# GpSimd's memset between gathers: 448 columns behind every third in place of 32 behind every second

**Profile.** The page is one execution under the profiler, slowest core; times in us unless marked ns, Lnnn a source line. Parts: engine busy times, 40 slices in busy tenths (PEclk is TensorE's granted clock), DMA queues, the critical chain, the costliest instruction groups (busy, mean ns, idle before and its releaser), DMA issues.

```text
span 441.3 us, 11174 instructions
## 1 busy us (share of the span) xinstructions
PE 356.8 (81%) x3670; PEld 291.1 (66%) x3670; DVE 326.9 (74%) x811; ACT 246.3 (56%) x552; POOL 259.4 (59%) x287
## 2 busy tenths in 40 slices
PE   5934295589999999999999999994399967977346
PEld 3322163578888999999999999954266554655224
DVE  2799997699998776777777777712698948948841
ACT  3477285488896778666666677763174513513100
POOL 0086103866666665555555557128888888888840
PEclk9987555599999999999999999998599997986687
DMA  7999883357877865666666656465324334334321
GB/s 235 277 223 303 298 282 98 98 147 202 188 182 220 230 180 166 180 179 181 178 179 181 179 159 198 128 199 185 105 85 120 103 112 120 100 114 121 111 79 48
DMA packets 53738, 73.64 MB, mean 167 GB/s; under 512 B 17461, under 2 KB 42071, under 8 KB 53687
## 3 DMA queue, kind: packets, MB, share of 16 engines
q1 hardware_dynamic: 37984, 38.78, 29.3%
q0 software_dynamic: 10704, 31.32, 25.7%
q10 hardware_dynamic: 4999, 2.88, 2.4%
HBM read 49.75 MB, written 21.10 MB: 161 GB/s over the span
## 4 chain that ended last, share of the span: by engine, by line
PE 43%; DVE 22%; POOL 19%; issue 9%; ACT 3%; DMA 3%; POOLq 0%; ACTq 0%; DVEq 0%
PE ps L1050 16%; PE ps L1067 15%; POOL W L462 10%; DVE W L794 5%; PE ps L1026 5%; POOL GR L462 5%; POOL TR L462 3%; PE ps L1014 2%; DVE XR L699 2%; PE ps L1149 2%; DVE TR L822 2%; DVE W L905 1%; DMA W<-y_dram,row_of 1%; PE ps L946 1%; DVE XR L771 1%
## 5 line engine op out<-in xcount | busy, mean ns | idle before, releaser
L451 POOL DMA_INDIRECT XR<-xs_dram,token_of x100 | 104.1, 1041 | 79.3 <-issue 41.9
L1050 PE MATMUL ps<-TR,W 128*88 128x128 f16 x1524 | 107.6, 221 | 0.8 <-DVE TR L813 0.8
L1067 PE MATMUL ps<-W,TR 88*128 x762 | 104.0, 272 | 3.2 <-DVE TR L822 3.0
L1050 PEld LDWEIGHTS ps<-TR,W 128*88 x1524 | 101.5, 121 | 2.5 <-DVE TR L813 1.0
L576 ACT ACTIVATE TR<-ps,b1s 88x128 f32<-88x128 f32 x254 | 78.4, 359 | 26.5 <-PE ps L1050 25.9
L1067 PEld LDWEIGHTS ps<-W,TR 88*128 88x128 f16 x762 | 68.9, 97 | 11.7 <-issue 2.4
L462 POOL DMA_INDIRECT W<-y_dram,row_of x56 | 57.9, 1034 | 28.6 <-DMA y_dram<-XR 15.6
L813 DVE COPY TR<-ps 128x512 f16<-128x512 f16 x127 | 53.2, 419 | 28.3 <-PE ps L1026 27.9
L586 ACT ACTIVATE XR<-ps,XR 128x256 f32<-128x256 f32 x100 | 47.3, 473 | 24.4 <-PE ps L1067 24.2
L822 DVE TENSOR_TENSOR TR<-TR 88x256 f16<-88x256 f32 x127 | 54.9, 432 | 4.3
L1026 PE MATMUL ps<-ch,XR 128*128 128x128 f16 x400 | 39.7, 223 | 9.8 <-DMA XR<-xs_dram,token_of 5.7
(11 more groups left out here) (153 smaller groups left out, 556.5 us busy)
## 6 DMA issues: line engine op xcount, KB each, us to landing
y_dram<-XR SPq DMA_DIRECT2D x127, 128.0 KB
W<-in_w SPq DMA_DIRECT2D x30, 352.0 KB
XR<-in_x SPq DMA_DIRECT2D x4, 512.0 KB, 7.6
xs_dram<-SR ACTq DMA_DIRECT2D x1, 2048.0 KB, 28.6
W<-in_x SPq DMA_DIRECT2D x1, 2048.0 KB, 9.6
out<-W SPq DMA_DIRECT2D x16, 128.0 KB
XR<-xs_dram,token_of POOLq DMA_INDIRECT x100, 3.2
GR<-in_w SPq DMA_DIRECT2D x3, 352.0 KB, 17.5
```

The lines of the kernel that those rows point to most:

```text
L451: eng.indirect_dma_start(out=xg[blk % XRING].bitcast(U16), out_offset=None, in_=xs_dram, in_offset=bass.IndirectOffsetOnAxis(ap=token_of[: ...
L1050: ins = eng.matmul(ps_h[blk % 3][:, m * P:(m + 1) * P], w1[m, k, part], xgT[:, r, x_part, :], start=(j == 0), stop=(j == 3 * KD - 1))
L1067: ins = eng.matmul(ps_y[blk % 3], h[:, r, m, :], w2[m, part], start=(j == 0), stop=(j == 5))
```

**Starting point.**

| | before |
|---|---|
| time, median of 3 runs (lowest to highest) | 443.81 us (443.77 to 450.82) |
| profiled execution, time / span | 443.09 us / 441.3 us |
| PE busy | 356.8 us, 81% |
| DVE busy | 326.9 us, 74% |
| ACT busy | 246.3 us, 56% |
| POOL busy | 259.4 us, 59%, 287 instructions |
| q0, software queue (the gathers) | 10704 packets, 31.32 MB, 25.7% of 16 engines' span |
| chain that ended last | PE 43%; DVE 22%; POOL 19%; issue 9%; ACT 3%; DMA 3% |
| L462, the tail's gathers, by target | W x56, 57.9 us; GR x24, 27.1 us; TR x16, 17.0 us |

**Reference program.**

```python
# x: (4, 512, 256) f32; 16 heads; 32 routed experts of 176 hidden units, the best 6 per token; 2 shared experts
xn = layernorm(x)
q, kv = heads(xn @ W_q.T), heads(xn @ W_kv.T)
qf, kvf = unit_norm(fft(q)), unit_norm(fft(kv))
attn = ifft(qf * cumsum(kvf, axis=time)).real @ W_o.T
shared = mean over 2 of (relu(xn @ sw1 + sb1) @ sw2 + sb2)
topk_p, topk_i = top_k(softmax(xn @ router_w + router_b), 6)      # topk_p is normalised to a sum of 1
routed = sum over the 6 chosen experts of topk_p * (relu(xn @ rw1 + rb1) @ rw2 + rb2)
out = x + attn + shared + routed
```

**Modification.**

`pause` becomes a tile of 448 columns of f32, in a part of the buffer XR that the tail doesn't use otherwise, in place of a tile of 32 columns of its own. The memset is issued behind the third and the sixth of a tile's six gathers, in place of behind the second, the fourth and the sixth: 32 memsets in place of 48. It still waits for the memset before it.

```diff
+        pause = cut(XR, (NPROD + SH) * S, 448)
+        assert (NPROD + SH) * S + 448 <= NT * D
...
-        pause = sb("pause", [P, 32], F32)
...
                         eng.indirect_dma_start(
                             out=rows[r][k], out_offset=None, in_=y_dram,
                             in_offset=bass.IndirectOffsetOnAxis(ap=row_of[:, t, k:k + 1], axis=0)).then_inc(s_r[r], 16)
-                        if k % 2 == 1:
-                            if t or k > 1:
-                                eng.wait_ge(s_pause, TOPK // 2 * t + k // 2)
-                            eng.memset(pause[:, :], 0.0).then_inc(s_pause, 1)
+                        if k % 3 == 2:
+                            if t or k > 2:
+                                eng.wait_ge(s_pause, 2 * t + k // 3)
+                            eng.memset(pause, 0.0).then_inc(s_pause, 1)
```

**Forecast.** The prediction took GpSimd's 96 gathers to pace the tail, so longer gaps are paid in full: 443.8 us plus 12 us for the long memsets (between sums of 9 and 13.6) made 455.5 us, range 447 to 461.

**After the run.** Change in run time: +2.2%.

| | before | after |
|---|---|---|
| median of 10 runs | 443.90 us | 458.94 us |
| profiled execution, time / span | 443.09 / 441.3 us | 460.99 / 459.2 us |
| POOL busy | 259.4 us | 272.9 us |
| the 96 gathers of the tail, sum | 102.0 us | 107.2 us |
| memsets of `pause` | 48, 6.9 us | 32, 15.7 us |

The kernel became slower: by 15.0 us or 3.4% between the medians. The ratio over undisturbed runs alone, which is the ratio given from here on, is 1.0224 (95% interval 1.0119 to 1.0328), but of the changed kernel only two of ten count for it (450.86 and 457.48 us), because a single one at 450.86 makes the others look disturbed. So it is clear that the kernel is slower; that it is so by over 2% is not settled by this interval, though eight of the ten lie between 457.48 and 460.90 us, over 3% above the kernel before. One execution took 1197.36 us and remains unexplained.

A forecast was written before the change was run, and what follows sets the result against it.

The forecast's parts named there:

- GpSimd's gathers set the end: Tail from 294.4 us: GpSimd's 96 gathers pace the program, so anything put between two of them is paid in full.
- Removing the small memsets gives back nothing: Between the tail's gathers: the 48 small memsets sit in gaps of 0.30 us there anyway; removal gives about zero.
- The term that was sized wrong: Gaps between the tail's gathers: a 448-column memset takes 0.57 us, adding 0.44 us at each of 31 gaps, 13.6 us.
- The prediction's doubt: Gaps with the long memset: if the 0.17 us runs beside it, the gap is some 0.6 us, the sum 9 us.
- VectorE only follows the gathers: In the tail, VectorE and TensorE have idle time and only follow the gathers; no cost was given for this.
- the way to the other side: Tail's gathers: long pauses clear their 11 us excess, time near 445 us; within 2% overall was given 0.25.
- its sums of 9 and 13.6: Added gap time in the tail: 9 us if the 0.17 us runs beside the memset, 13.6 us if behind it.
- its memset term: Gaps between the tail's gathers: the long memsets add 12 us, put between the sums of 9 and 13.6 us.
- its larger sum: Gaps between the tail's gathers: 31 x 0.44 = 13.6 us added, with the 0.17 us behind each long memset.

**Why the prediction was right, and where its sum was off.**

**What bounds the tail.** The prediction said that GpSimd's gathers set the end, so that whatever stands between two of them is paid in full. That was right. In the traces before and after, the span's growth of 17.9 us is the sum of 10.7 us in gaps between gathers, 5.2 us in gathers, 2.1 us behind the last gather and a start 0.2 us earlier.

**The main cause.** The memset of 448 columns takes 0.49 us and 0.17 us follow it, where two gathers stand 0.30 us apart anyway; 31 such gaps stand before a gather, which makes 10.7 of the 17.9 us by which the traces differ. With 384 columns in place of 448 the gathers' durations came out as before the change (101.9 against 102.0 us), and that kernel was slower by 8.6 us, close to the 9.6 us that its memsets make by the same sum. With VectorE's unbroken run of operations broken by waits in both kernels, the difference between them was 8.9 us on one chip; of these two the kernel before had its end set by VectorE and not by the gathers.

**Removing the small memsets gives back nothing.** This was right. Without any memset the kernel took 443.66 us, with 32 columns behind every third gather 445.33, against 443.88 for the kernel before on the same chip; in both the 95% interval of the ratio contains 1.

**The term that was sized wrong.** The prediction took 1.06 ns a column from a single memset of 512 columns of f16 in another part of the kernel and got 0.57 us, so 0.44 us a gap and 13.6 us in all. Columns of f32 cost (490 - 143) / 416 = 0.83 ns, the gap grew by 0.36 us and not 0.44, and the term was 10.7 us. Whether the type or something else made the f16 memset slower was not tested. The prediction's doubt, that the 0.17 us might run beside the memset (a sum of 9 us), was unfounded: they came behind a memset of 0.14 us and one of 0.49 us alike.

**The term that was missing.** The prediction kept the gathers' 102 us constant, said that VectorE only follows the gathers, and named as the way to the other side that their excess of 11 us over undisturbed ones might come from gathers too close on each other, and be cleared by pauses. The excess grew instead, and its source was another engine: VectorE does not only follow the gathers, it also holds them up. It runs a dozen operations and more without a gap, nearly all reading two tensors of SBUF, and a gather that falls in that run can be held up. Nine gathers of over 4 us stand in four of the eight traces: two in the changed kernel, two with 32 columns behind every third gather, four with 448 behind every second, one without a memset. All nine end 0.90 to 0.92 us after VectorE began an addition that reads one operand from PSUM. Breaking VectorE's run by waits of its own, with the memsets untouched, brought the changed kernel's gathers from 107.2 to 99.0 us and its time from 15.0 us above the kernel before to 3.8 us above it (458.94 against 443.90 us, and on another chip 450.08 against 446.29). The same waits brought the gathers of the kernel before from 102.0 to 96.5 us and its time from 446.29 to 441.15 us. That VectorE's run lengthens gathers is therefore shown.

**What picks the gathers that get long is not shown.** In the kernel before, six gathers fall in the same unbroken run and took 0.97 to 1.58 us. The pace of the gathers seems to matter, since their sum was 107.2 us with 448 columns and 101.9 with 384, but no trace tells which gather will be held.

**The Trainium skill on this.** The page "SBUF — State Buffer", section "Who interferes with whom", says that a VectorE instruction with two SBUF inputs contends with a GpSimd instruction that reads SBUF, not with one that only writes. This agrees with the traces: a gather, which takes its row numbers from the SBUF tile `row_of`, was lengthened, while the memsets, which only write, kept to 485 to 497 ns. The same section tells of a probe in which `tensor_tensor` did not stall DMA, and infers as the reason that it leaves alone the write interface that the generation of descriptors needs. The indirect gathers here did not escape: they took 4 to 5.6 us beside such operations. Whether a gather waits to read row numbers or for something else was not separated.

**Why the forecast still held.** The forecast of 455.5 us with a range of 447 to 461 contained the 458.94 us partly by luck. (443.8 + 12 is 455.8; the 0.3 us change nothing.) It put the memsets at 12 us, between its sums of 9 and 13.6, where 10.7 were measured, and had nothing for the lengthened gathers (5.2 us in the trace, some 4 us between the medians). By its memset term alone, as measured, it would have said 454.5 us. Even its larger sum, 457.4 us, falls short of the time; the too large price of a column hid part of the missing term.

**What stays open.** Each kernel has one trace, so how often it meets long gathers was not measured. The medians don't follow the traces' sums: with 32 columns behind every third gather the trace has 110.1 us of gathers, 8.1 more than before, but is of the longest of ten executions (451.31 us), and the median is 445.33 us. Executions of the kernel before reach 450.82 us as well; whether they had long gathers is not known. The waits on VectorE also shift the gathers against its operations, so a part of what they gave back could be a lucky alignment; against that speaks that the four executions of either kernel with the waits lie within 4.1 us, and that in the kernel before gathers of 1.2 us and more became rare too (5 in place of 22). The execution at 1197.36 us and the one at 450.86 us have no trace.

**What to carry to other kernels.**

When one engine's queue sets the end, read the gap that is between its instructions anyway. A filler that fits into it together with the idle time that follows the filler is free (0.14 + 0.17 us in a gap of 0.30 us here), and a longer one costs its excess times its count. Don't take the mean duration of that engine's instructions as given, but list the longest ones and look at what the other engines did in those very microseconds. An engine off the critical path that never pauses can hold up the one on it; here extra waits behind some of VectorE's operations made the kernel before 1.1% faster (0.5 to 1.7%).

**What the runs showed of the hardware.**

A gather issued by GpSimd, 0.95 us undisturbed, took 4.09, 4.43 or 5.64 us in nine cases beside a gapless run of VectorE operations with two SBUF inputs. Each of the nine stayed on while 7 to 11 such operations ended, and ended 0.90 to 0.92 us after an operation with an input from PSUM began. Other gathers in the same run took 0.97 to 1.58 us. With gaps made behind some of VectorE's operations no gather took over 1.83 us. Shortening 32 memsets by 0.05 us each, which is 1.7 us in all, moved the time by 6.5 us between the medians, and the gathers' sum in the traces by 5.3 us.
